# State-space layer of a four-layer block: the causal cumulative sums are spread by TensorE into PSUM instead of by a DMA through DRAM and a GpSimd mask

**Profiler page.** The page is one execution under the profiler, slowest core; times in us unless marked ns, Lnnn a source line. Parts: engine busy times, 40 slices in busy tenths (PEclk is TensorE's granted clock), DMA queues, the critical chain, the costliest instruction groups (busy, mean ns, idle before and its releaser), DMA issues. The chain is left out here.

```text
span 4772.6 us, 56716 instructions
## 1 busy us (share of the span) xinstructions
PE 4423.0 (93%) x19733; PEld 2579.9 (54%) x19733; DVE 2498.8 (52%) x5806; ACT 1686.8 (35%) x3237; POOL 199.2 (4%) x324
## 2 busy tenths in 40 slices
PE   6999988999999999999999997999797896899997
PEld 2444445756666575666657565666465443333332
DVE  5666643242524324252432524887877776566664
ACT  2444432232232323223222323444342221355554
POOL 0222200000000000000000000000000000000000
PEclk8999989999999999999999998999898898899999
DMA  2011011211111111111121111000000000101011
GB/s 79 15 18 18 15 61 67 75 63 65 63 76 62 75 75 63 63 70 72 62 75 75 60 64 50 1 1 1 1 1 17 1 1 15 21 14 20 15 19 40
DMA packets 50517, 196.76 MB, mean 41 GB/s; under 512 B 9624, under 2 KB 19232, under 8 KB 32936
## 3 DMA queue, kind: packets, MB, share of 16 engines
q1 hardware_dynamic: 50240, 193.04, 12.2%
HBM read 169.54 MB, written 4.33 MB: 36 GB/s over the span
## 5 line engine op out<-in xcount | busy, mean ns | idle before, releaser
L1061 PE MATMUL l_exp_out<-l_w,l_hidden 128*128 128x256 f32 x4096 | 918.9, 385 | 22.5 <-DVE l_moe L1316 22.2
L1051 PE MATMUL l_hid<-l_xn_t,l_w 128*128 128x512 f32 x2048 | 893.6, 594 | 15.3 <-ACT l_hidden L1173 15.3
L1061 PEld LDWEIGHTS l_exp_out<-l_w,l_hidden 128*128 128x128 f32 x4096 | 781.4, 192 | 147.3 <-DVE l_moe L1316 28.6
L1173 ACT ACTIVATE l_hidden<-l_hid,l_w 128x512 f32<-128x512 f32 x512 | 350.6, 686 | 977.0 <-PE l_hid L1051 977.0
L1051 PEld LDWEIGHTS l_hid<-l_xn_t,l_w 128*128 128x128 f32 x2048 | 389.6, 191 | 489.6 <-issue 465.2
L446 DVE TENSOR_REDUCE l3f_row_max<-l3f_bank 128x1 f32<-128x512 f32 x512 | 328.1, 686 | 187.3 <-PE l3f_bank L329 187.0
L402 ACT ACTIVATE l3f_prob_t<-l3f_bank 128x512 f32<-128x512 f32 x512 | 278.0, 596 | 225.8 <-PE l3f_bank L336 225.8
L1316 DVE SCALAR_TENSOR_TENSOR l_moe<-l_exp_out,l_gates,l_moe 128x256 f32<-128x256 f32 x256 | 122.8, 482 | 445.8 <-PE l_exp_out L1061 441.1
L443 DVE CUSTOM_DVE_ANT_0 l_masked<-l_bank,l_mask 128x256 f32<-128x256 f32 (+3 forms) x512 | 226.7, 487 | 170.4 <-PE l_bank L329 169.5
L336 PE MATMUL l3f_bank<-l3f_qk_t 32*128 32x512 f32 x1024 | 312.5, 637 | 2.9 <-ACT l3f_prob_t L402 2.5
L329 PE MATMUL l3f_bank<-l3f_qk_t 32*128 32x512 f32 x1024 | 298.8, 646 | 8.3 <-DMA l3f_qk_t<-l3f_set_rows 8.0
(11 more groups left out here) (444 smaller groups left out, 6089.3 us busy)
## 6 DMA issues: line engine op xcount, KB each, us to landing
l_w<-in_w SPq DMA_DIRECT2D x128, 1024.0 KB, 6.8
l_mix<-l_cum SPq DMA_DIRECT2D x32, 512.0 KB, 4.0
l_qk_t<-l_packed SPq DMA_DIRECT2D x128, 64.0 KB
l3f_qk_t<-l3f_packed SPq DMA_DIRECT2D x128, 64.0 KB
all_x<-in_x SPq DMA_DIRECT2D x8, 512.0 KB, 8.7
out_x<-all_x SPq DMA_DIRECT2D x8, 512.0 KB, 5.7
l_hidden<-in_fp4w SPq DMA_DIRECT2D x1, 2304.0 KB
l_qk_t<-l_max_rows SPq DMA_DIRECT2D x128, 2.0 KB
```

What stands on the lines that cost most here:

```text
L1051: ins = nc.tensor.matmul(bank[:, :], w1[:, e % 2, c, f * P:(f + 1) * P], xn_t[:, c, :], start=c == 0, stop=c == CT - 1)
L1061: ins = nc.tensor.matmul(bank[:, 0:C], hidden[:, e % 2, f, j * P:(j + 1) * P], w2[:, e % 2, f, :], start=f == 0, stop=f == HF - 1)
L1173: hid.empty(nc.scalar.activation(hidden[:, e % 2, f, :], bank[:, :], ACT.Relu, bias=w[:, B1][:, e * HF + f:e * HF + f + 1]), (e, f))
```

**Old kernel.**

- median of three runs: 4780.36 us (4774.37 to 4789.25)
- profiled execution, its own time: 4774.37 us
- span in the profile: 4772.6 us
- mean granted TensorE clock: 0.967 of full speed
- busy in the span: PE, DVE, ACT, POOL: 93%, 52%, 35%, 4%
- DMA `l_mix<-l_cum`: 32 of 512 KB, 4.0 us to landing
- mask on GpSimd, line 1239: 32, 40.5 us in all, 1266 ns each

**Computes.**

```python
def segsum(x):
    ...
    s = jnp.cumsum(xe, axis=-2)
    mask_diag = jnp.tril(jnp.ones((T, T), bool), 0)
    return jnp.where(mask_diag, s, -jnp.inf)
...
A_cumsum = jnp.cumsum(A, axis=-1)
Lmat = jnp.exp(segsum(A))
Y_diag = jnp.einsum('bclhn,bcshn,bhcls,bcshp->bclhp', C, B, Lmat, x)
decay_states = jnp.exp(A_cumsum[:, :, :, -1:] - A_cumsum)
states = jnp.einsum('bclhn,bhcl,bclhp->bchpn', B, decay_states, x)
...
Y = (Y_diag + Y_off).reshape(b, L, h, p)
# experts
h = jax.nn.relu(jnp.einsum('td,edf->etf', xt, W1) + b1[:, None, :])
y = jnp.einsum('etf,efd->etd', h, W2) + b2[:, None, :]
out = jnp.einsum('etd,te->td', y, gates)
```

**Patch.** The two matrices of the mask, an identity and a causal matrix with -1e30 above, are copied once as bf16 in layer 0. In layer 1 TensorE fills two more banks for each chunk, `da` and `db`, of four heads each: one bf16 matmul of 512 columns writes the mask, and for each head a float32 matmul of 128 columns, with the head's `da` column repeated as the stationary operand and the upper triangle as the moving one, adds the cumulative sums, the same in every partition. ScalarE takes the exponential straight out of these banks. The matmul of `cum_rows`, its copy on VectorE, the write to DRAM, the four reads of a batch and the masks on GpSimd go away.

```diff
@@ -840,6 +840,8 @@
             st.link(V.tensor_scalar(by_tile(halves[:, 1, :])[:, :, P // 2:P], one_of, NEG, None, ALU.mult))
             dve.sem_inc(halves_ready, 1)
             V.tensor_copy(mask[:, T - P:T], cst[:, C_CAUSAL:C_CAUSAL + P])
+            V.tensor_copy(mask_eye[:, :], cst[:, C_IDENT:C_IDENT + P])
+            V.tensor_copy(mask_causal_t[:, :], cst[:, C_CAUSAL_T:C_CAUSAL_T + P])
             inverses(1, slice(0, FIRST))
             normalise(0)
             dve.wait_ge(wq_loaded, 32)
@@ -895,7 +897,7 @@
 L1_SIZES = (CT * SI, CT * SI, CT * 2 * C_ROW, CT * (SH + E), FT * C, XF * TAPS, XF, TJ * (SH + E), SH, SI, FT, E * HF)
 
 
-def layer1(nc, w_dram, b2_dram, w1_dram, w2_dram, x_all, cst):
+def layer1(nc, w_dram, b2_dram, w1_dram, w2_dram, x_all, cst, mask_eye, mask_causal_t):
     (WZ, WX, WBC, WS, WO, CW, CB, SB, ALOG, DROW, NW, B1), width = spans(*L1_SIZES)
     with ExitStack() as ctx:
         a = Alloc(nc, ctx, "l1")
@@ -913,8 +915,6 @@
         x_tok, x_dt, x_dec = a.sb("x_tok", [P, TJ, SI]), a.sb("x_dt", [P, TJ, SI]), a.sb("x_dec", [P, 2, SI])
         b_tok = a.sb("b_tok", [P, TJ, SN])
         cb, mix = a.sb("cb", [P, 2, P]), a.sb("mix", [P, 2, SH, P])
-        cum_rows = a.sb("cum_rows", [TJ * SH, P])
-        cum_dram = nc.dram_tensor("l1_cum", [TJ, SH, P], F32).ap()
         state, y, y_off = a.sb("state", [SN, SI]), a.sb("y", [P, TJ, SI]), a.sb("y_off", [P, SI])
         sum_sq, rms, out_scale = a.sb("sum_sq", [P, TJ]), a.sb("rms", [P, TJ]), a.sb("out_scale", [P, TJ])
         half, tau_lo, width_, tau = a.sb("half", [P, TJ, E]), a.sb("tau_lo", [P, TJ]), a.sb("width_", [P, TJ]), a.sb("tau", [P, TJ])
@@ -929,7 +929,7 @@
             if j >= 1:
                 chunk_names += [f"yd{j - 1}"] + ([f"yo{j - 1}"] if j > 1 else []) + ([f"st{j - 1}"] if j < TJ else [])
             if j < TJ:
-                chunk_names += [f"cb{j}"]
+                chunk_names += [f"cb{j}", f"da{j}", f"db{j}"]
         first_names = [f"xt{c}" for c in range(CT)] + ["small"]
         names = [f"xb{f}" for f in range(XF)] + [f"z{j}" for j in range(TJ)] \
             + ["gt"] + [f"b2{j}" for j in range(TJ)] + ["cum"] + [f"xk{j}" for j in range(TJ)] + ["bt"] + chunk_names \
@@ -949,8 +949,6 @@
         gates_ready, y_ready, sum_sq_ready, mean_ready, rms_ready, moe_ready, gate_ready, da_ready, act_prepared = (
             a.sem(n) for n in ("gates_ready", "y_ready", "sum_sq_ready", "mean_ready", "rms_ready", "moe_ready", "gate_ready",
                                "da_ready", "act_prepared"))
-        cum_written, cum_masked, mix_exp = a.sem("cum_written"), a.sem("cum_masked"), a.sem("mix_exp")
-        cum_loaded = [a.sem(f"cum_loaded{j}") for j in range(TJ)]
         DVE_PREP, BISECT_STEPS = 1, 8
         ROUTE_STEPS = 8 + BISECT * BISECT_STEPS
         DVE_PER = LayerNorm.LINKS + 11 + ROUTE_STEPS
@@ -979,24 +977,11 @@
                 sp.dma_start(w1[:, e % 2], w1_dram[e]).then_inc(w1_loaded[e % 2], 16)
                 sp.dma_start(w2[:, e % 2], w2_dram[e]).then_inc(w2_loaded[e % 2], 16)
 
-            def spread_cums(j):
-                sp.dma_start(mix[:, j % 2].rearrange("p h l -> p (h l)"),
-                             cum_dram[j].rearrange("h l -> (h l)").partition_broadcast(P)).then_inc(cum_loaded[j], 16)
-
-            def stream(b, n, jobs):
+            def stream(b, n):
                 for e in range(n):
                     nxt = (e + 2) % E
                     hid.wait_filled(sp, b, (e, HF - 1))
                     sp.dma_start(w1[:, e % 2], w1_dram[nxt]).then_inc(w1_loaded[e % 2], 16)
-                    if e == 1:
-                        jobs.wait_emptied(sp, b, "cum")
-                        sp.dma_start(cum_dram.rearrange("j h l -> (j h) l"), cum_rows[:, :]).then_inc(cum_written, 16)
-                        sp.wait_ge(cum_written, 16 * (b + 1))
-                        spread_cums(0)
-                        spread_cums(1)
-                    if 2 <= e < TJ:
-                        jobs.wait_filled(sp, b, f"yd{e - 2}")
-                        spread_cums(e)
                     exp_out.wait_filled(sp, b, (e, TJ - 1))
                     sp.dma_start(w2[:, e % 2], w2_dram[nxt]).then_inc(w2_loaded[e % 2], 16)
 
@@ -1005,8 +990,8 @@
             load(0)
             load(1)
             with sp.Fori(0, B - 1) as b:
-                stream(b, E, ring)
-            stream(B - 1, E - 2, last_ring)
+                stream(b, E)
+            stream(B - 1, E - 2)
 
         @block.tensor
         def _(pe):
@@ -1068,6 +1053,15 @@
                     bank = jobs.open(pe, b, f"cb{j}")
                     jobs.fill(nc.tensor.matmul(bank[:, 0:P], conv[0:SN, FT, j * P:(j + 1) * P], c_t[:, j * P:(j + 1) * P],
                                                start=True, stop=True), f"cb{j}")
+                    for i, name in enumerate(("da", "db")):
+                        bank = jobs.open(pe, b, f"{name}{j}")
+                        nc.tensor.matmul(bank[:, :], mask_eye[:, :], mask_causal_t[:, :].unsqueeze(1).to_broadcast([P, 4, P]),
+                                         start=True, stop=False)
+                        for h in range(4):
+                            ins = nc.tensor.matmul(bank[:, h * P:(h + 1) * P],
+                                                   da[:, j, 4 * i + h:4 * i + h + 1].to_broadcast([P, P]), upper,
+                                                   start=False, stop=h == 3)
+                        jobs.fill(ins, f"{name}{j}")
 
                 def chunk_products(j):
                     pe.wait_ge(mix_ready, (b * TJ + j + 1) * 2)
@@ -1111,9 +1105,7 @@
                             pe.wait_ge(da_ready, b + 1)
                             bank = jobs.open(pe, b, "cum")
                             nc.tensor.matmul(bank[:, 0:TJ * SH], upper, da[:, :, :], start=True, stop=True)
-                            nc.tensor.matmul(bank[:, TJ * SH:2 * TJ * SH], ones, da[:, :, :], start=True, stop=True)
-                            jobs.fill(nc.tensor.matmul(bank[0:TJ * SH, P:2 * P], da[:, :, :].rearrange("p j h -> p (j h)"), upper,
-                                                       start=True, stop=True), "cum")
+                            jobs.fill(nc.tensor.matmul(bank[:, TJ * SH:2 * TJ * SH], ones, da[:, :, :], start=True, stop=True), "cum")
                             pe.wait_ge(conv_act, (b + 1) * (XF + 1))
                             for j in range(TJ):
                                 if j == TJ - 1:
@@ -1206,11 +1198,13 @@
                     if e < 1 + TJ:
                         j = e - 1
                         copy_out(f"cb{j}", cb[:, j % 2, :], P)
-                        act.wait_ge(cum_masked, b * TJ + j + 1)
-                        for h in range(SH):
-                            ins = nc.scalar.activation(mix[:, j % 2, h, :], mix[:, j % 2, h, :], ACT.Exp,
-                                                       bias=neg_cum[:, j * SH + h:j * SH + h + 1])
-                        ins.then_inc(mix_exp, 1)
+                        for i, name in enumerate(("da", "db")):
+                            bank = jobs.wait_filled(act, b, f"{name}{j}")
+                            for h in range(4):
+                                k = j * SH + 4 * i + h
+                                ins = nc.scalar.activation(mix[:, j % 2, 4 * i + h, :], bank[:, h * P:(h + 1) * P], ACT.Exp,
+                                                           bias=neg_cum[:, k:k + 1])
+                            jobs.empty(ins, f"{name}{j}")
                     if 2 <= e < 2 + TJ:
                         j = e - 2
                         act.wait_ge(y_ready, b * TJ + j + 1)
@@ -1234,17 +1228,10 @@
 
         @block.gpsimd
         def _(pool):
-            def mask(b, j):
-                pool.wait_ge(cum_loaded[j], 16 * (b + 1))
-                nc.gpsimd.affine_select(mix[:, j % 2], mix[:, j % 2], [[0, SH], [1, P]], ALU.is_ge, NEG, 0, -1).then_inc(cum_masked, 1)
-
-            for b in range(B):
-                mask(b, 0)
+            with pool.Fori(0, B) as b:
                 ring.wait_emptied_through(pool, b, [f"xk{j}" for j in range(TJ)])
                 for j in range(TJ):
                     nc.gpsimd.tensor_tensor(y[:, j, :], x_tok[:, j, :], w[:, DROW], ALU.mult).then_inc(skip_ready, 1)
-                for j in range(1, TJ):
-                    mask(b, j)
 
         @block.vector
         def _(dve):
@@ -1348,7 +1335,6 @@
 
                         N = TJ * SH
                         bank = jobs.wait_filled(dve, b, "cum")
-                        V.tensor_copy(cum_rows[:, :], bank[0:N, P:2 * P])
                         jobs.empty(V.tensor_copy(cums[:, 0:2, :], bank[:, 0:2 * N].rearrange("p (a n) -> p a n", a=2)), "cum")
                         jobs.wait_emptied(dve, b, "cum")
                         V.tensor_scalar(neg_cum[:, :], cums[:, 0, :], -1.0, None, ALU.mult)
@@ -1387,8 +1373,7 @@
                             jobs.wait_emptied(dve, b, f"st{j}")
```

(10 more changed lines are left out.)

**Forecast.** TensorE was taken to bound layer 1; 48 us of new matmuls, less 1.6 for the row sums, less 20 of waiting, plus 4 of new bank waits, gave +30 us: 4810 us, range 4792 to 4830.

**Outcome.** Run time went up by 0.93%.

| | before | after |
|---|---|---|
| median | 4779.9 us (4774.37 to 4789.25, 4 runs) | 4825.9 us (4817.68 to 4828.19, 4 runs) |
| span in the profile | 4772.6 us | 4825.5 us |
| TensorE's matmul records | 19733 | 20293 |
| GpSimd busy | 199.2 us | 166.9 us |
| moved by the large DMA queue | 193.04 MB | 176.13 MB |

The changed kernel takes 1.0093 of the time before (95% interval 1.0075 to 1.0111): 0.93% slower, or about 45 us.

A forecast was written before the change was run, and what follows sets the result against it.

The forecast's parts named there:

- TensorE bounds this stage, so what is added comes to the end: Layer 1, 500 to 3000 us: TensorE busy 2383.7 of 2500 us, so work added to its stream comes almost whole to the end.
- A float32 product of 128 columns costs 0.12 us: New sums matmuls in TensorE's stream: 3.8/32 = 0.12 us each, so eight a chunk cost about 1.0 us.
- A bf16 mask matmul of 512 columns costs 0.25 us: New mask matmuls of each chunk: estimated at half of 0.44 us and a little for the load, 0.5 us for two.
- Once the way through DRAM is gone, 20 us of waiting come back: Expert 1: TensorE's 22.2 us wait for VectorE to empty an expert bank was put down to the DRAM way; 20 us off.
- The removed row-sum matmul saves 1.6 us, new bank waits cost 4 us: Row-sum matmul gone: 0.2 us a batch, 1.6 us; `da0` and `db0` waiting for late copies of `xk2`, `xk3`: 4 us added.
- The strongest counter-case: Layer 1: weight loads mostly hidden, chunk 1.0 us, whole 22 us wait and about 12 us of others gone; about 4776 us.
- The far side: New sums matmuls: weight loads of the repeated column not hidden would give some 60 us, and 4830 us.

**Why the prediction was right in direction and range, and low in size.**

The prediction said 4810 us, 30 us slower; measured were 4825.9 us, 46 us slower by the medians.

**The main cause.** TensorE sets the time of layer 1, and the change gives it 2.23 us more to do in each of 32 chunks: 71 us of matmuls in its stream, to replace a DMA, a mask on GpSimd and a VectorE copy that cost TensorE almost nothing. With these matmuls added and the whole old way kept beside them, the kernel took 1.0112 of the time before; the changed kernel took 1.0093. With the sums in bf16, which cuts a chunk to 0.89 us, it took 1.0016. So the time follows what is put into TensorE's stream, and taking the DMA way out is worth little: 9 us by the two ratios, whose intervals overlap. The order of time says the same. In a batch that no clock dip disturbs, TensorE starts on its last expert 6.96 us later than before with the matmuls added beside the old way, 5.52 us later in the changed kernel, 4.16 us later without the mask matmuls and 1.18 us later with bf16 sums. Times eight batches that is 56, 44, 33 and 9 us; measured, by the ratios on 4780 us, were 54, 45, 32 and 8 us.

**"TensorE bounds this stage, so what is added comes to the end": right.** From one batch's first sums matmul on, chunks 1 to 3 each push everything behind them back by 2.1 us, and nothing is made up later: the offset stands at 5.52 us at expert 6 and at expert 7.

**"A float32 product of 128 columns costs 0.12 us": wrong, the step that failed.** It divided a group's busy time by its count and took the result for one `matmul` of the source, as the text on the profile before also says. But one float32 `matmul` of the source leaves two records: the one matmul of the old row sums shows as x4 in a stretch of two batches, and the new sums as 128 records for 64 matmuls. The true price is 0.89 / 4 = 0.22 us. Eight cost 1.8 us, not 1.0, the chunk 2.23 us, not 1.5, and all 32 chunks 71 us, not 48. This alone is 23 us. Changing only the operands' type to bf16 brought four sums from 0.89 to 0.23 us, a quarter. The Trainium skill says the same on its page "FP8 and Floating Point Precision", section "TensorE Precision Notes": true FP32 takes "4 passes through PE array". The trace agrees, 0.22 against 0.057 us, and a record of 0.11 us fits two passes.

**"A bf16 mask matmul of 512 columns costs 0.25 us": right, by luck.** It takes 0.22 us from start to start, and without the two of them a chunk was 0.34 us shorter. The estimate was half of 0.44 us, taken for a float32 matmul of 512 columns. That was again the price of one record, and a whole float32 matmul costs twice as much; the price fell by a factor of four with the type, as the sums show, and not by two. The two errors cancelled. The busy time of the masks' group, 6.1 / 16 = 0.38 us, would have been too high, since it counts the tail that the next matmul overlaps.

**"Once the way through DRAM is gone, 20 us of waiting come back": the size nearly right, the reason only in part.** The products of expert 1 took 16.90 us and take 13.81 us, 3.09 us a batch or 24.7 us in all. But with the DRAM way kept and only the matmuls added, they took 14.48 us: in that kernel 2.42 of the 3.09 us go because TensorE comes later to a bank that VectorE empties at the same time as ever. Only the rest, 0.67 us a batch or 5 us in all, is left for the shorter way to buy on top. With chunk 0 alone on the new way the products took 14.23 us, TensorE was 0.44 us earlier from there on, 3.5 us in eight batches, and the kernel took 0.9969 of the time before (-15 us, of which the rest is not tied to the edit): at chunk 0 the new matmuls are paid by the wait, at chunks 1 to 3 by nothing.

**"The removed row-sum matmul saves 1.6 us, new bank waits cost 4 us": the balance near, both reasons wrong.** The removed matmul had two records, so it took 0.43 us a batch and not 0.2: the sums matmuls ahead of the transposes take 0.36 us instead of 0.79, 3.4 us less over eight batches. But this saves nothing. TensorE next waits for ScalarE's first copy of `xk`, which comes at the same time as ever: the last transposes start 3.02 us after the first sums matmul before and after, and the wait there grew from 5.6 to 9.2 us, 3.6 us more. In all three kernels that have the row-sum matmul (the one before, and the two variants built on it) this wait is 5.6 us, in all three without it 9.2 us. The waits that were forecast, of the new banks for the late copies of `xk2` and `xk3`, did not occur: no mask matmul waits in any batch. The two terms together are 0 us, where the prediction had +2.4.

**The sum again, with measured terms:** 71.4 - 24.7 = 46.7 us, with the two last terms cancelling, against the 30 us that were forecast: 23 us too little for the chunks, 4.7 us too little coming back, 2.4 us too much for the banks. That the time still fell within the range, 4 us below its upper end, is in part luck: with the true price of a chunk and the other terms as forecast the sum gives 4834 us, outside it. From the first matmul of layer 1 to the last start of an expert product the profiles differ by 43.5 us. By the granted clock, summed over that stage in stretches of 16 us, 29.7 us were lost before and 27.8 us after, so at an equal clock it would be 45.4 us. The medians differ by 46 us. The strongest counter-case, a time near 4776 us, needed a chunk of 1.0 us and some 12 us less of other waits; the chunk took 2.23 us, and the wait for ScalarE's `hidden` is 15.3 us before and after. The far side, 4830 us, was said to come from weight loads that are not hidden. The runs do not need them: float32 records of 512, 256 and 128 columns take 244.2 / 562 = 0.43, 13.81 / 64 = 0.22 and 0.11 us, in step with their columns, so nothing is left over for a load on top. Records of 64 columns are the exception, with 15.2 / 128 = 0.12 us, and what sets that price is open. The runs do not quite exclude a part of the loads at 128 columns either, as the change to bf16 also cut a weight load from 190 to 98 ns.

**What to carry to other kernels.**

Price a matmul by start-to-start times of the same type and size, and check how many records one source-level matmul leaves before dividing by a count: in float32 there were two, and together they cost four times the bf16 matmul. When one engine bounds a stage, moving work onto it from a DMA and an idle engine pays only where that engine waits for exactly this work, here at one chunk of four; take the wait there and leave the rest where it was. A matmul taken out right ahead of a wait saves nothing, and an engine that is given less work can fall back into a wait that had gone, as TensorE did with bf16 sums, for 3.7 us. And before crediting a vanished wait to the thing that was removed, ask how much of it any added work in front of the wait would have hidden.

**What the runs showed of the hardware.**

Taking the mask off GpSimd let its products `y = x_tok * D` start right behind the copies of `x_tok`, next to VectorE's products `x_dt`, which had run alone before. VectorE's line before and after, both with its GpSimd neighbour (min, median and max ns):

```profile
L1358 DVE TENSOR_TENSOR l_x_dt<-l_x_tok,l_dt x32: 684/687/694, 768.1 to 2723.0; 128x512 f32<-128x512 f32 x32
```
```profile
L1245 POOL TENSOR_TENSOR l_y<-l_x_tok,l_w x32: 1081/1086/2068, 771.6 to 2728.1; 128x512 f32<-128x512 f32 x32
```
```profile
L1344 DVE TENSOR_TENSOR l_x_dt<-l_x_tok,l_dt x32: 691/1574/1581, 774.4 to 2767.5; 128x512 f32<-128x512 f32 x32
```
```profile
L1234 POOL TENSOR_TENSOR l_y<-l_x_tok,l_w x32: 1533/1537/1627, 774.5 to 2768.5; 128x512 f32<-128x512 f32 x32
```

With two SBUF operands on each side, both engines slowed: VectorE's product from 687 to 1574 ns and GpSimd's from 1086 to 1537 ns, in step. The Trainium skill, page "SBUF — State Buffer", section "Who interferes with whom", puts such a slowdown down to a pair of ports that the two engines share under an exclusive lock. The trace agrees in kind; full turns would make 687 + 1086 = 1773 ns a pair, and 1574 and 1537 ns are somewhat less. In the changed kernel it cost nothing: VectorE's first expert sum ended at about 1068.5 us, ahead of TensorE's need for the bank. But VectorE is later there than it could be: its four products take 5.18 us in that batch, against 2.50 us before. With bf16 sums, where they are as slow, TensorE did wait 3.7 us in all for VectorE; whether the slow products caused that was not tested.
